# Four linear-attention layers on eight cores: keys from PSUM, one input split a tile, three bank pairs, first two tiles of 256 columns

## The chip, the cores and the metric

The kernel runs on one Trainium2 chip, on all 8 of its cores at once. Every core holds the whole sequence for the first three layers (rolled so that its own 512 tokens lie at a fixed place) and does the same work, so there is no communication. The metric is the device time in microseconds of the slowest core, for the whole program.

## The reference, cut to what matters

The first part of the program is four layers of linear attention with a feed-forward part, over 4096 tokens of 256 features. It is about three quarters of the time and the only part that the change touches.

```
for i in range(4):
    q = x @ Wq[i] + bq[i];  k = x @ Wk[i] + bk[i];  v = x @ Wv[i] + bv[i]
    Q = elu(q) + 1;  K = elu(k) + 1
    KV = sum over tokens of K * v;  Ksum = sum over tokens of K
    V = Q * KV / (Q * Ksum + 1e-6)
    a = gelu(gelu(V @ Wo[i] + bo[i]))
    x = layernorm(a + x)
    x = layernorm(gelu(gelu(x @ W1[i] + b1[i]) @ W2[i] + b2[i]) + x)
```

KV and Ksum are sums over all tokens, so no token's V can be made before the keys and values of every token are there. That splits a layer into a projection stage, a joint (the sums, then the attention of the first tile) and the feed-forward turns. After the four layers come a mixture of experts, a gated scan and a routed feed-forward part, which stay as they are.

## The kernel before, in words

Everything lies with features on the 128 partitions and tokens along the columns. KC = 2 is the number of 128-feature chunks. Each float32 product is made of three matmuls: input and weight are split into a rounded high part and a remainder (low part), and `products` (L107) issues high x high, high x low and low x high. The high part is a cast, the low part a subtraction; of the input in the projection stage the cast is DVE's (`high`, L887) and the subtraction POOL's (L517).

The tokens are cut into NT = 8 tiles of T = 512 columns, in the fourth layer of the windows of 320 and 512 columns that the core needs later (only for the queries and what follows them). A layer has 16 units: `kv` units make keys and values of a tile (24 matmuls), `q` units its queries (12). Each unit makes its own split of the input. The order is kv 0 to 6, q 0, q 1, kv 7, and then in the joint q 2 to 7 between the steps of the first tile's attention.

For a kv unit ACT reads the key bank twice (L616 max(k,0) and L617 max(-k,0)) and takes the exponential (L619). DVE takes one off (L945), adds the positive part from SBUF with a sum over the columns (L949, a pass over two SBUF operands), casts the input of the unit after next (L899), and multiplies with the value bank (L956). POOL makes the low part of the next input and the low part of one piece of the layer's remaining weights (L505), whose high part ACT made (L624). For a q unit the last pass is L965.

When the sums are there (`tot`, L963), `value` (L967) makes V of a tile, chunk by chunk: L976, a reciprocal (L978), L980. ACT rounds it (`v_high`, L628), POOL makes the rest (`v_low`, L524), PE multiplies with Wo (`product_a`), ACT takes two gelus (`gelus_a`), DVE adds x (`sum_a`), PE transposes to tokens (`tokens_a`), DVE takes mean and variance, POOL the power (L219), DVE normalises (L212), PE transposes back (`channels_a`), ACT writes high part and value (`evac_norm_a`, L649 and L650), DVE the low part (`rest_a`, L997).

The feed-forward part runs in turns. Turn j does the feed-forward products of tile j, the attention of tile j + 1, the V of tile j + 2 and the second norm of tile j - 1. In it PE runs n = 0 to 9: `first_product(n)`, `second_product(n - 2)`, and the transposes and the attention product at fixed n (L865). ACT takes the gelus of hidden chunk n (L692, L695), POOL the low part (L560). Every engine has its own written order, and the four orders meet in semaphores: ACT's `v_high` of the next tile's second chunk is the last thing of a turn, ahead of `gelu_f2` of the next turn, and POOL's norm operations stand ahead of the low parts of hidden chunks 2 and 4.

V of all tiles but the second has one buffer. So the V of tile t + 1 waits for the attention product of tile t:

```
                if v != 1:

                    wait(dve, s["wo_mm"], h)
```

## Time and profile before

| what | us |
|---|---|
| median of three runs | 1668.81 |
| the three runs | 1665.73, 1668.81, 1704.72 |
| the profiled execution | 1660.1 |
| its span, slowest core (the cores: 1651.7 to 1658.4) | 1658.4 |

The profiled execution's own time is its span and 1.7 us around it. The three runs are other executions of the same kernel; their median lies 0.5% above the profiled one. The profile gives, for each instruction, engine, line, operands, start and duration. PE is TensorE, PEld its weight loads, DVE VectorE, ACT ScalarE, POOL GpSimd. A matmul's duration includes its passage through the array; what one costs is read from the distance between two starts.

### The profile page before, as it was taken

The page shows a single profiled execution, that of the slowest core. Times are in us where ns is not written, and L with a number is a line of the kernel's source. Part 1 is how long each engine was busy: PE and PEld are TensorE (multiplying, and loading weights), DVE is VectorE, ACT ScalarE, POOL GpSimd, SP SyncE. Part 2 cuts the span into 40 slices and gives each one's busy share as a digit, 9 for nine tenths or more (in the row PEclk, how much of TensorE's full clock was granted, in tenths as well). Part 3 has the DMA queues.
Part 4 walks back from the last instruction along what each step waited for, and adds up shares of the span by engine and source line. Part 5 has one row for each costly group of instructions (what it writes and reads, how often), then busy time and mean ns, then how long its engine had stood idle before and what let it go on. Part 6 is the DMA issues. An engine that isn't in the chain of part 4 may idle for free. (4 is left out here: it accounts for less than half of the span.)

```text
span 1658.4 us, 20912 instructions; the slowest of 8 cores (1651.7 to 1658.4 us)
## 1 busy us (share of the span) xinstructions
PE 1376.6 (83%) x6246; PEld 1098.1 (66%) x6246; DVE 1026.7 (62%) x1700; ACT 911.1 (55%) x1377; POOL 775.5 (47%) x512
## 2 busy tenths in 40 slices
PE   6886999998877999988868999988566799964496
PEld 6664777776655777766647777776465798754274
DVE  5598766743897766644897666626843466746311
ACT  2577556655667566555676556646444676633211
POOL 2563564555563545555544454545423574325111
PEclk9997999999988999999989999999878899977598
DMA  6120000000100000000100000000120433030000
GB/s 199 52 58 1 1 1 1 1 1 1 59 18 1 0 1 1 1 1 13 56 9 1 1 1 1 1 0 25 31 96 1 111 125 103 26 130 1 0 1 13
DMA packets 15796, 47.40 MB, mean 29 GB/s; under 512 B 1204, under 2 KB 6716, under 8 KB 12872
## 3 DMA queue, kind: packets, MB, share of 16 engines
q1 hardware_dynamic: 15688, 46.07, 8.8%
q8 instruction: 54, 0.88, 0.2%
q14 instruction: 54, 0.44, 0.1%
HBM read 45.52 MB, written 0.55 MB: 28 GB/s over the span
## 5 line engine op out<-in xcount | busy, mean ns | idle before, releaser
L560 POOL TENSOR_TENSOR h_l<-hf,h_h 128x512 fp32r<-128x512 f32 (+1 forms) x208 | 276.7, 1336 | 233.2 <-ACT h_h L695 232.9
L692 ACT ACTIVATE hf<-ps,prm 128x512 f32<-128x512 f32 (+1 forms) x208 | 142.8, 687 | 307.1 <-PE ps L124 216.3
L119 PE MATMUL ps<-xa_h,whi 128*128 128x512 f32 x360 | 152.0, 422 | 40.9 <-DVE neg L956 23.1
L119 PE MATMUL ps<-x_h,whi 128*128 128x512 f32 (+1 forms) x416 | 173.0, 416 | 15.5 <-ACT x L650 8.1
L517 POOL TENSOR_TENSOR xa_l<-xcur,xa_h 128x1024 fp32r<-128x1024 f32 (+1 forms) x58 | 145.5, 2514 | 75.5 <-DVE xa_h L899 72.8
L120 PE MATMUL ps<-x_h,wlo 128*128 128x512 f32 (+1 forms) x416 | 165.1, 397 | 0.0
L857 PE MATMUL ps<-h_h,whi 128*128 128x512 f32 (+1 forms) x416 | 164.4, 396 | 0.0
L858 PE MATMUL ps<-h_h,wlo 128*128 128x512 f32 (+1 forms) x416 | 163.2, 393 | 0.0
L120 PE MATMUL ps<-xa_h,wlo 128*128 128x512 f32 x360 | 148.5, 413 | 0.0
L978 DVE RECIPROCAL V<-V 128x512 f32<-128x512 f32 (+1 forms) x44 | 145.1, 3298 | 5.2 <-DVE V L976 0.9
L695 ACT ACTIVATE h_h<-ps,prm 128x512 fp32r<-128x512 f32 (+1 forms) x208 | 142.0, 683 | 0.0
L616 ACT ACTIVATE pos<-ps,prm 128x512 f32<-128x512 f32 (+1 forms) x116 | 79.5, 686 | 102.2 <-PE ps L124 91.4
L861 PE MATMUL ps<-h_l,whi 128*128 128x512 f32 (+1 forms) x416 | 130.8, 396 | 5.8 <-POOL h_l L560 5.7
L124 PE MATMUL ps<-x_l,whi 128*128 128x512 f32 (+1 forms) x416 | 133.0, 402 | 2.4 <-DVE x_l L997 1.4
L124 PE MATMUL ps<-xa_l,whi 128*128 128x512 f32 x360 | 120.0, 416 | 13.8 <-POOL xa_l L517 13.8
L119 PEld LDWEIGHTS ps<-xa_h,whi 128*128 128x128 f32 x360 | 73.6, 204 | 64.9 <-issue 48.9
L119 PEld LDWEIGHTS ps<-x_h,whi 128*128 128x128 f32 x416 | 80.0, 192 | 38.9 <-issue 25.7
L528 POOL TENSOR_TENSOR v_l<-V,v_h 128x512 fp32r<-128x512 f32 (+1 forms) x44 | 63.9, 1456 | 86.2 <-ACT v_h L633 86.2
L124 PEld LDWEIGHTS ps<-x_l,whi 128*128 128x128 f32 x416 | 78.6, 194 | 26.8 <-issue 11.1
L861 PEld LDWEIGHTS ps<-h_l,whi 128*128 128x128 f32 x416 | 76.1, 190 | 30.0 <-issue 15.8
L124 PEld LDWEIGHTS ps<-xa_l,whi 128*128 128x128 f32 x360 | 69.8, 200 | 37.9 <-issue 23.7
L857 PEld LDWEIGHTS ps<-h_h,whi 128*128 128x128 f32 x416 | 80.1, 192 | 16.7
(321 smaller groups left out, 3230.2 us busy)
## 6 DMA issues: line engine op xcount, KB each, us to landing
xcur<-in_wmoe SPq DMA_DIRECT2D x9, 1024.0 KB, 5.2
stage_b<-in_wl SPq DMA_DIRECT2D x16, 320.0 KB, 2.9
wide<-in_wmoe SPq DMA_DIRECT2D x5, 1024.0 KB, 5.0
xt<-in_x SPq DMA_DIRECT2D x8, 512.0 KB, 7.1
stage_b<-in_wl SPq DMA_DIRECT2D x16, 256.0 KB, 2.6
xcur<-in_wf SPq DMA_DIRECT2D x4, 1024.0 KB, 11.1
wide<-in_wmod SPq DMA_DIRECT2D x2, 1536.0 KB, 13.9
stage_a<-in_wl SPq DMA_DIRECT2D x4, 768.0 KB, 5.7
```

What stands on the lines that cost most here:

```text
L119: pe.matmul(out, wh, mh, start=start and i == 0, stop=False)
L120: pe.matmul(out, wl, mh, start=False, stop=False)
L124: mm = pe.matmul(out, wh, ml, start=False, stop=stop and i == k - 1)
L517: pool.tensor_tensor(xa_l[:, i % 2, :, 0:w], xcur[:, :, a:a + w], xa_h[:, i % 2, :, 0:w].bitcast(F32), ALU.subtract).then_inc(s["xa_l_s"], 1)
L560: pool.tensor_tensor(h_l[:, n % R_HH, 0:w], hf[:, n % R_HF, 0:w], h_h[:, n % R_HH, 0:w].bitcast(F32), ALU.subtract).then_inc(s["h_l_s"], 1)
L616: act.activation(pos[:, i % 2, c, 0:w], ps[:, bank, 0:w], ACT.Relu, bias=vec(L, bias, c))
L692: act.activation(hf[:, n % R_HF, 0:w], ps[:, n % R_BANK, 0:w], ACT.Gelu_apprx_tanh, bias=vec(L, "b1", n))
L695: act.activation(h_h[:, n % R_HH, 0:w], ps[:, n % R_BANK, 0:w], ACT.Gelu_apprx_tanh, bias=vec(L, "b1", n)).then_inc(s["h_s"], 1)
L857: pe.matmul(ps[:, 2 + c, 0:w], wh, h_h[:, n % R_HH, 0:w], start=n == 0, stop=False)
L858: pe.matmul(ps[:, 2 + c, 0:w], wl, h_h[:, n % R_HH, 0:w], start=False, stop=False)
L861: mm = pe.matmul(ps[:, 2 + c, 0:w], weight(whi, W_2, n, D, c), h_l[:, n % R_HH, 0:w], start=False, stop=n == FC - 1)
L978: dve.reciprocal(out, out).then_inc(s["rec_s"], 1)
```

## The change

The first three layers now have NL = 9 tiles: two of 256 columns and seven of 512. There is one unit a tile, with one split of the input for keys, values and queries. Units 0 to 5 make all three side by side; units 6 to 8 make keys and values, and their queries follow in the joint. The fourth layer has units of 320, 512, six times 512, and 192 columns, with queries beside the first two. The buffers of the input split are those of the feed-forward part (`slot`), so a layer's first split no longer waits for the last second product of the layer before.

Products take the bank pairs 4, 0, 2 in turn. ACT now reads the key bank once (max(-k,0)) and takes the exponential. DVE adds the bias to the exponential (two instructions of 512 columns), and takes max(k, -bias) from PSUM in the pass that adds and sums. For queries ACT reads the bank a second time, after the exponential. `warm` is a one-element gelu that loads ACT's table ahead of its first use.

```diff
-FULL_TILES = tuple((t * T, T) for t in range(NT))
+TILES = ((0, T // 2), (T // 2, T // 2)) + tuple((t * T, T) for t in range(1, NT))
+NL = len(TILES)
...
+LAST_UNITS = WINDOW_TILES + tuple((a, min(T, N - a)) for a in range(WIN, N, T))
...
-        neg, pos = sb("neg", [P, 2, KC, T]), sb("pos", [P, 2, KC, T])
-        with ExitStack() as first:
-            fb = lambda n, s, dt=F32: first.enter_context(nc.sbuf_tensor(n, s, dt))
-            xa_h, xa_l = fb("xa_h", [P, 2, KC, T], F32R), fb("xa_l", [P, 2, KC, T], F32R)
+        R_NEG = 3
+        neg, pos = sb("neg", [P, R_NEG, KC, T]), sb("pos", [P, KC, T])
...
+        def beside(L):
+            return range(6) if L < LAYERS - 1 else range(len(WINDOW_TILES))
+        def fill(L):
+            return range(6, NL) if L < LAYERS - 1 else range(0)
...
+        def slot(u):
+            if u == 6:
+                return h_h[:, 0:2], h_l[:, 0:2]
+            r = {7: 0, 8: 1}.get(u, (u + 1) % 2)
+            return x_h[:, r], x_l[:, r]
...
+        PRODUCTS = [[(kind, u) for u in range(NL) for kind in ("kvq" if u in beside(L) else "kv")] + [("q", u) for u in fill(L)] for L in range(LAYERS)]
...
+        def bank_of(L, kind, u):
+            if kind == "q" and u in fill(L):
+                return (6, 0, 6)[u - fill(L).start]
+            return (4, 0, 2)[PRODUCTS[L].index((kind, u)) % 3]
...
+        def before_in_banks(L, kind, u):
+            n, bank = PRODUCTS[L].index((kind, u)), bank_of(L, kind, u)
+            same = [p for p in PRODUCTS[L][:n] if bank_of(L, *p) == bank]
+            if same:
+                return read_of(L, *same[-1])
...
                         v_low(L, v, 0)
                     if n == 2 and norm is not None:
-                        pool.wait_ge(s["var_b"], g)
-                        deviation(pool, m, m.rstd_b, m.veps_b, tiles(L)[norm][1]).then_inc(s["rs_b"], 1)
+                        norm_b(L, norm)
                     if n == 4 and attn is not None and j > 0:
                         norm_a(L, attn)
                     pool.wait_ge(s["h_s"], g * FC + n + 1)
                     pool.tensor_tensor(h_l[:, n % R_HH, 0:w], hf[:, n % R_HF, 0:w], h_h[:, n % R_HH, 0:w].bitcast(F32), ALU.subtract).then_inc(s["h_l_s"], 1)
-                    if j == 0 and n == 1:
-                        v_low(L, 1, 1)
-                    if j == 0 and n == 5:
+                    if j == 0 and n in (1, 2):
+                        v_low(L, 1, n - 1)
+                    if j == 0 and n == 6:
                         norm_a(L, attn)
                 if j == 0 and v is not None:
...
+            def negatives(L, kind, u):
+                w, g, bank = units(L)[u][1], g_of(L, u), bank_of(L, kind, u)
+                out, free = neg_of(L, kind, u)
+                bias, mm, done = ("bk", s["k_mm"], s["neg_k"]) if kind == "k" else ("bq", s["q_mm"], s["neg_q"])
+                if free:
+                    act.wait_ge(*free)
                 for c in range(KC):
-                    bank = banks(kind, t) + c
                     act.wait_ge(mm, KC * g + c + 1)
-                    act.activation(pos[:, i % 2, c, 0:w], ps[:, bank, 0:w], ACT.Relu, bias=vec(L, bias, c))
...
+                    act.activation(out[:, c, 0:w], ps[:, bank + c, 0:w], ACT.Relu, bias=vec(L, bias, c, nprm), scale=-1.0).then_inc(done, 1)
+            def exponentials(L, kind, u):
+                w, g = units(L)[u][1], g_of(L, u)
+                out, _ = neg_of(L, kind, u)
+                act.wait_ge(s["neg_" + kind], KC * (g + 1))
+                act.activation(out[:, :, 0:w], out[:, :, 0:w], ACT.Exp, scale=-1.0).then_inc(s["elu_" + kind], 1)
...
+            def positives(L, u):
+                w, g, bank = units(L)[u][1], g_of(L, u), bank_of(L, "q", u)
+                wait(act, s["q_done"], g)
+                for c in range(KC):
+                    act.activation(pos[:, c, 0:w], ps[:, bank + c, 0:w], ACT.Relu, bias=vec(L, "bq", c)).then_inc(s["q_read"], 1)
...
+            def project(L, u):
+                if L and u == 0:
+                    gelu_f2(L - 1, END)
+                keys(L, u)
+                if u < PARTS:
+                    src, at, n = part_of_rest(L, u)
+                    act.wait_ge(stage_b_in[u % SLOTS], 16 * (2 * L + u // SLOTS + 1))
                     act.activation(whi[:, at:at + n], src, ACT.Identity).then_inc(s["high_s"], 1)
-                if close and i == 2:
-                    close[1](L - 1)
+                if L and u == 2:
+                    evac_norm_b(L - 1, END)
+                if u in beside(L):
+                    queries(L, u)
...
+            def gelu_table():
+                act.activation(warm[:], warm[:], ACT.Gelu_apprx_tanh)
...
+                late = fill(L)
+                if late:
+                    queries(L, late[0])
                 v_high(L, 0, 0)
+                if late:
+                    negatives(L, "q", late[1])
+                    exponentials(L, "q", late[1])
                 v_high(L, 0, 1)
-                q(2)
-                high(4)
+                gelu_table()
                 gelus_a(L, 0)
-                q(3)
-                high(5)
-                q(4)
-                v_high(L, 1, 0)
+                if late:
+                    positives(L, late[1])
+                    negatives(L, "q", late[2])
+                    exponentials(L, "q", late[2])
                 evac_norm_a(L, 0)
-                q(5)
+                gelu_table()
...
+                            v_high(L, 1, n - 1)
+                        if n == 3 and fill(L):
+                            positives(L, fill(L)[2])
+                        if n == 4:
                             gelus_a(L, attn)
                     else:
-                        if n == 1 and attn is not None:
+                        if n == (4 if j == 1 else 1) and attn is not None:
```

On PE and DVE (`attention_steps` returns the n of attention product, transposes and transposes back: `{0: (4, 6, 8), 1: (3, 5, 7)}.get(j, (0, 4, 6))`):

```diff
+            def product_of(L, kind, u):
+                free = before_in_banks(L, kind, u)
+                if free:
+                    pe.wait_ge(*free)
+                if kind == "k":
+                    pe.wait_ge(s["xa_h_s"], g_of(L, u) + 1)
...
+                        into(L, "k", u, W_K, c, c == 0).then_inc(s["k_mm"], 1)
+                elif kind == "v":
...
+                        into(L, "q", u, W_Q, c, False).then_inc(s["q_mm"], 1)
...
+            def project(L, u):
+                if u == 0:
+                    wait(pe, s["stage_a_free"], L)
+                product_of(L, "k", u)
+                if L and u == 2:
+                    channels_b(L - 1, END)
+                product_of(L, "v", u)
+                if u in beside(L):
+                    product_of(L, "q", u)
+                if L and u == 0:
+                    tokens_b(L - 1, END)
...
             def prologue(L):
-                fill = list(rest_of_units(L))
-                for i in fill[:3]:
-                    project(L, i, ())
-                pe.wait_ge(s["low_s"], NT * (L + 1))
+                for u in fill(L):
+                    product_of(L, "q", u)
+                pe.wait_ge(s["low_s"], PARTS * (L + 1))
+                pe.wait_ge(s["tot_s"], L + 1)
                 product_a(L, 0)
-                for i in fill[3:5]:
-                    project(L, i, ())
                 tokens_a(L, 0)
                 channels_a(L, 0)
-                for i in fill[5:]:
...
-                at_product, at_tokens, at_channels = (3, 5, 7) if j == 0 else (0, 4, 6)
+                at_product, at_tokens, at_channels = attention_steps(j)
...
+            def high(L, u):
+                (a, w), (hi, _) = units(L)[u], slot(u)
+                if u == 6:
+                    wait(dve, s["w2_mm"], FC * g_of(L, 0))
+                elif u >= 2:
+                    dve.wait_ge(*products_of_unit(L, {7: 3, 8: 4}.get(u, u - 2)))
...
+            def key_value(L, u):
+                g, w = g_of(L, u), units(L)[u][1]
+                e, _ = neg_of(L, "k", u)
+                dve.wait_ge(s["elu_k"], g + 1)
+                for c in range(KC):
+                    k = dve.tensor_scalar(e[:, c, 0:w], e[:, c, 0:w], vec(L, "bk", c), None, ALU.add)
+                k.then_inc(s["plus_s"], 1)
+                dve.wait_ge(s["plus_s"], g + 1)
+                for c in range(KC):
+                    k = dve.scalar_tensor_tensor(out=e[:, c, 0:w], in0=ps[:, bank_of(L, "k", u) + c, 0:w], scalar=vec(L, "bk", c, nprm), in1=e[:, c, 0:w],
+                                                 op0=ALU.max, op1=ALU.add, accum_out=acc[:, c, u:u + 1])
+                k.then_inc(s["kk_s"], 1)
+                dve.wait_ge(s["kk_s"], g + 1)
+                dve.wait_ge(s["v_mm"], g + 1)
+                for c in range(KC):
+                    k = dve.scalar_tensor_tensor(out=e[:, c, 0:w], in0=ps[:, bank_of(L, "v", u) + c, 0:w], scalar=vec(L, "bv", c), in1=e[:, c, 0:w],
+                                                 op0=ALU.add, op1=ALU.mult, accum_out=acc[:, KC + c, u:u + 1])
+                k.then_inc(s["kv_done"], 1)
+            def minus_one(L, u):
+                w, g = units(L)[u][1], g_of(L, u)
+                e, _ = neg_of(L, "q", u)
+                dve.wait_ge(s["elu_q"], g + 1)
+                dve.tensor_scalar(e[:, :, 0:w], e[:, :, 0:w], -1.0, None, ALU.add).then_inc(s["minus_s"], 1)
+            def plus_one(L, u):
+                (a, w), g = units(L)[u], g_of(L, u)
+                e, _ = neg_of(L, "q", u)
+                dve.wait_ge(s["minus_s"], g + 1)
+                dve.wait_ge(s["q_read"], KC * (g + 1))
+                dve.scalar_tensor_tensor(out=Q[:, :, a:a + w], in0=e[:, :, 0:w], scalar=1.0, in1=pos[:, :, 0:w], op0=ALU.add, op1=ALU.add).then_inc(s["q_done"], 1)
+            def query(L, u):
+                minus_one(L, u)
+                plus_one(L, u)
```

In turn 0 DVE now takes `sum_a` and the statistics ahead of the next V, whose first pass (`denominator`) stands before the norm and the rest (`quotient`) behind it.

How the order moves, first on DVE in the middle of the first layer's projection stage. Before, the rows of one kv unit and the start of the next (`neg` holds the exponential, `pos` the positive part, `prm` and `nprm` the biases and their negatives, `wide` the queries):

```order
L945 TENSOR_SCALAR neg<-neg 128x1024
L949 SCALAR_TENSOR_TENSOR neg,acc<-neg,pos 128x512 x2
L899 CAST xa_h<-xcur 128x1024
L956 SCALAR_TENSOR_TENSOR neg,acc<-ps,prm,neg 128x512 x2
L945 TENSOR_SCALAR neg<-neg 128x1024
```

Now, one unit with queries beside the keys:

```order
L931 TENSOR_SCALAR neg<-neg,prm 128x512 x2
L935 SCALAR_TENSOR_TENSOR neg,acc<-ps,nprm,neg 128x512 x2
L941 SCALAR_TENSOR_TENSOR neg,acc<-ps,prm,neg 128x512 x2
L949 TENSOR_SCALAR neg<-neg 128x1024
L956 SCALAR_TENSOR_TENSOR wide<-neg,pos 128x2x512
L910 CAST h_h<-xcur 128x1024
```

The pass with two SBUF operands (L949) became two short passes (L931) and one that reads PSUM (L935); the cast of a later input moved behind the queries.

Second, DVE in the first layer from the end of turn 0 to the statistics of turn 1. Before (`V` is the one buffer, `x_l` the low part that the next turn's first product needs, `f` the sum for the second norm):

```order
L976 TENSOR_SCALAR V<-wide,tot 128x512
L978 RECIPROCAL V<-V 128x512
L980 SCALAR_TENSOR_TENSOR V<-wide,tot,V 128x512
L997 TENSOR_TENSOR x_l<-x,x_h 128x1024
L904 TENSOR_TENSOR f<-f,x 128x1024
L976 TENSOR_SCALAR V<-wide,tot 128x512
L978 RECIPROCAL V<-V 128x512
L980 SCALAR_TENSOR_TENSOR V<-wide,tot,V 128x512
L200 BN_STATS stats_b<-ps 128x6 x4
L204 BN_AGGR mv_b<-stats_b 128x2 x4
L207 TENSOR_SCALAR veps_b<-mv_b 128x4
```

Now:

```order
L214 TENSOR_SCALAR ga<-ps,mv_a,rstd_a 128x256 x2
L996 RECIPROCAL V<-V 128x512
L998 SCALAR_TENSOR_TENSOR V<-wide,tot,V 128x512
L1021 TENSOR_TENSOR x_l<-x,x_h 128x2x256
L990 TENSOR_SCALAR V<-wide,tot 128x512
L996 RECIPROCAL V<-V 128x512
L998 SCALAR_TENSOR_TENSOR V<-wide,tot,V 128x512
L915 TENSOR_TENSOR f<-f,x 128x2x256
L990 TENSOR_SCALAR V<-wide,tot 128x512
L996 RECIPROCAL V<-V 128x512
L998 SCALAR_TENSOR_TENSOR V<-wide,tot,V 128x512
L202 BN_STATS stats_b<-ps 128x6 x2
```

The normalised rows of turn 0's attention tile (L214) now come ahead of the V of tile 2, and `x_l` (L1021) stands between that V's two chunks; the V of tile 3 keeps its place ahead of the second norm's statistics.

Third, POOL in the first layer, from the end of turn 0 (before: from its last low parts) through turn 1:

```order
L560 TENSOR_TENSOR h_l<-hf,h_h 128x512 x2
L528 TENSOR_TENSOR v_l<-V,v_h 128x512 x2
L560 TENSOR_TENSOR h_l<-hf,h_h 128x512 x2
L219 TENSOR_TENSOR rstd_b<-veps_b,minus_half 128x4
L560 TENSOR_TENSOR h_l<-hf,h_h 128x512
L528 TENSOR_TENSOR v_l<-V,v_h 128x512
L560 TENSOR_TENSOR h_l<-hf,h_h 128x512
L219 TENSOR_TENSOR rstd_a<-veps_a,minus_half 128x4
L560 TENSOR_TENSOR h_l<-hf,h_h 128x512 x4
```

Now:

```order
L548 TENSOR_TENSOR v_l<-V,v_h 128x512 x2
L570 TENSOR_TENSOR h_l<-hf,h_h 128x256 x2
L221 TENSOR_TENSOR rstd_b<-veps_b,minus_half 128x2
L570 TENSOR_TENSOR h_l<-hf,h_h 128x256
L548 TENSOR_TENSOR v_l<-V,v_h 128x512
L570 TENSOR_TENSOR h_l<-hf,h_h 128x256
L221 TENSOR_TENSOR rstd_a<-veps_a,minus_half 128x4
L570 TENSOR_TENSOR h_l<-hf,h_h 128x256 x4
L548 TENSOR_TENSOR v_l<-V,v_h 128x512
```

The order is the same, on 256 columns: the power of the second norm (`rstd_b`) stands ahead of the low part of hidden chunk 2, that of the first norm (`rstd_a`) ahead of chunk 4. What moved is PE's side: in turn 1 the attention product stands at n = 3 and not at n = 0.

## Rows read from the trace of the kernel before

**Rows 1.** The page's head: the span.

```profile
span 1658.4 us, 20912 instructions; the slowest of 8 cores (1651.7 to 1658.4 us)
```

**Rows 2.** Busy time by stage: layer two from its projection on, then layer four.

```profile
core 1: us, PE busy (x) PEld busy (x) DVE busy (x) ACT busy (x) POOL busy (x), PEclk, DMA share, GB/s
405.67:475.67 70.00, 58.30 (x244) 44.85 (x244) 58.27 (x94) 45.61 (x65) 42.68 (x20) 0.98 0.13 41
475.67:517.75 42.08, 25.98 (x89) 19.93 (x89) 37.20 (x43) 30.55 (x41) 18.58 (x9) 0.76 0.03 8
517.75:550.46 32.71, 28.90 (x126) 22.72 (x124) 25.15 (x27) 19.53 (x29) 14.96 (x10) 0.95 0.00 1
550.46:764.44 213.98, 203.12 (x952) 159.89 (x952) 124.30 (x220) 123.84 (x195) 111.06 (x82) 0.99 0.00 1
1122.69:1194.56 71.87, 55.43 (x232) 43.60 (x232) 55.93 (x101) 43.31 (x63) 38.47 (x19) 0.94 0.05 15
1194.56:1218.68 24.12, 5.91 (x25) 4.81 (x25) 14.85 (x22) 6.57 (x11) 3.80 (x4) 0.57 0.66 215
```

**Rows 3.** Who waited for whom, of PE, whole span (total, times, longest).

```profile
PE ps L140 <- DVE ga L212: 25.4, 6, 6.1
PE ps L119 <- ACT v_h L633: 24.8, 4, 13.4
PE ps L119 <- DVE neg L956: 23.1, 9, 3.2
```

**Rows 4.** Timeline of DVE and POOL in one kv unit: start, duration.

```profile
448.99 0.68 DVE L899 CAST xa_h<-xcur 128x1024 fp32r<-128x1024 f32 x1
...
449.82 2.41 POOL L517 TENSOR_TENSOR xa_l<-xcur,xa_h 128x1024 fp32r<-128x1024 f32 x1 [1.92 <-DVE xa_h L899]
...
450.27 0.74 DVE L956 SCALAR_TENSOR_TENSOR neg<-ps,prm,neg 128x512 f32<-128x512 f32 x1
...
451.05 1.73 DVE L945 TENSOR_SCALAR neg<-neg 128x1024 f32<-128x1024 f32 x1
...
452.19 1.74 POOL L505 TENSOR_TENSOR wlo<-stage_b,whi 128x512 fp32r<-128x512 f32 x1
...
452.89 1.59 DVE L949 SCALAR_TENSOR_TENSOR neg<-neg,pos 128x512 f32<-128x512 f32 x1
```

**Rows 5.** Groups by form: times, then busy us, mean ns of one.

```profile
L978 DVE RECIPROCAL V<-V 128x512 f32<-128x512 f32 x42 | 140.8, 3353 | 4.7 <-DVE V L976 0.5
...
L619 ACT ACTIVATE neg<-neg 128x1024 f32<-128x1024 f32 x57 | 60.4, 1060 | 4.7
...
L505 POOL TENSOR_TENSOR wlo<-stage_b,whi 128x512 fp32r<-128x512 f32 x16 | 25.7, 1606 | 10.1 <-ACT whi L624 10.1
...
L560 POOL TENSOR_TENSOR h_l<-hf,h_h 128x320 fp32r<-128x320 f32 x8 | 7.2, 915 | 13.0 <-ACT h_h L695 13.0
...
L978 DVE RECIPROCAL V<-V 128x320 f32<-128x320 f32 x2 | 4.3, 2152 | 0.6 <-DVE V L976 0.5
...
L692 ACT ACT_TABLE_LOAD x3 | 3.8, 1283 | 0.1
```

**Rows 6.** Timeline of DVE in the joint of layer two.

```profile
478.75 0.18 DVE L963 TENSOR_REDUCE tot<-acc 128x4 f32<-128x32 f32 x1
...
480.22 3.35 DVE L978 RECIPROCAL V<-V 128x512 f32<-128x512 f32 x1
...
509.54 1.90 DVE L212 TENSOR_SCALAR ga<-ps,mv_a,rstd_a 128x256 f32<-128x256 f32 x4 [1.26 <-POOL rstd_a L219]
```

**Rows 7.** Timeline of PE: two neighbouring matmuls of 512 columns.

```profile
435.69 0.39 PE L120 MATMUL ps<-xa_h,wlo 128*128 128x512 f32 x1
435.92 0.39 PE L119 MATMUL ps<-xa_h,whi 128*128 128x512 f32 x1
```

**Rows 8.** Timeline of PE: two neighbouring matmuls of 256 columns.

```profile
1419.57 0.28 PE L119 MATMUL ps<-gla_h,n_h 128*128 128x256 f32 x1
1419.69 0.28 PE L120 MATMUL ps<-gla_h,n_l 128*128 128x256 f32 x1
```

442 lines of the change are left out of this document (187 added, 255 removed).

## The prediction

> **What bounds the kernel now.** I read the page's head first: a span of 1658.4 us [rows 1]. The profiled execution took 1660.1 us, its span and 1.7 us around it; the sum below is made against that, and the median of the runs shown, 1668.81, lies 8.7 us (0.5%) higher. Then the table of stretches, which cuts layer two where PE changes its stage; layer three repeats it. The projection stage, up to the last value matmul, takes 70.00 us, the joint up to the first feed-forward product 42.08, turn 0 32.71, the seven other turns 213.98: 358.8 in all [rows 2]. Two neighbouring matmuls of 512 columns start 0.23 us apart [rows 7]. The projection stage holds 216 of them, 49.7 us; the joint 72 + 12, 19.3 us; turn 0 108, 24.8 us. So the projection stage loses some 20 us, the joint 23, turn 0 8, while an ordinary turn (108 matmuls and 32 transposes in 213.98 / 7 = 30.6 us) is near PE's own pace. Who waited for whom says the same for PE: for the normalised rows (25.4 us in 6 waits), for the rounded V (24.8 in 4, one of 13.4 in the last layer), for the value pass of DVE, which frees a bank (23.1 in 9) [rows 3].
>
> Why does the value pass come late? In the timeline DVE's L945 starts as soon as the pass before it ends, but takes 1.73 us: POOL's L517 runs from 449.82 to 452.23, and L945 ends 0.55 us after that. Then POOL's L505 takes its turn and L949 ends 0.55 us after it. L956, which reads PSUM, takes 0.74 us while L517 runs [rows 4]. So DVE passes over SBUF alone and POOL's subtractions run one after the other, in alternation. By the Trainium skill (SBUF — State Buffer, Who interferes with whom) DVE with two SBUF inputs or in a two-port mode and GpSimd exclude one another for whole instructions, and a pass with one SBUF input outside those modes does not; the trace agrees. In this alternation a kv unit holds L899 0.6 (its start to the next pass's), the free L945 0.6 (as many columns), L949 2 x 0.6, L517 2.4 and L505 1.3 (an estimate: it has half of L517's columns; its mean of 1.6 holds waits) [rows 4, 5]: 6.1 us against 24 x 0.23 = 5.5 on PE. That is why the stage is slower than PE.
>
> **The projection stage, layers one to three.** The new stage also holds four more queries: 8 x 24 + 5 x 12 matmuls of 512 columns = 58.0 us; the 256-column ones start 0.12 us apart [rows 8], which adds 0.4. The transposes of the layer before are as they were, some 2 us. A unit with queries is 36 x 0.23 = 8.3 us on PE. Its alternating part is two L931 0.7, L949 0.6, L956 1.2, L910 0.6, POOL 2.4 and 1.3: 6.8 us. That fits, but not where it falls. Key bank: the next unit's keys (8.3 us later, so 5.5 us after this unit's last key matmul) wait for L935. From the last key matmul: ACT's pass 0.7 (estimate: as DVE's on 512 columns) and exponential 1.1 [rows 5], 0.2 for semaphores, L931 0.7 (as L945, which has as many columns), L935 twice 0.7, as L956: 4.1 us, if free. But the cast of the next input ends just before L931 may start, POOL takes 2.4 us at once, one L931 follows, then POOL's weight piece 1.3, then the other L931. Followed through unit by unit, this makes a period of 9.5 us where PE wants 8.3: I find waits of 2.6, 1.3 and 1.4 us at units 4, 5 and 6, 1.5 and 0.7 around units 7 and 8, and 2.1 at unit 2 behind the closing of the layer before. Bounds: 0 (the two passes and the casts never collide) to 2.4 us a unit, seven times. Ahead of the first product I expect hardly a wait, since the split no longer waits for h_h. Sum: 60.4 + 9.6 + 2.5 for steps after waits = 72.5, against 70.00: +2.5 a layer, though three queries less stay for later. In layer one, with no closing before it, +0.5.
>
> **The joint.** Counted from the last value matmul. The sums stay at 3.1 us (478.75 against 475.67 [rows 2, 6]). A reciprocal costs 3.353 us on 512 columns and 2.152 on 320 [rows 5], so an estimated 1.75 on 256; with 0.8 us for the two short passes of a chunk and their waits both chunks of V are there at 8.9 and not at 13.6. PE has three queries (8.3 us) in that time, so the wait for the rounded V (24.8 us in four, less the 13.4 of the last layer: 3.8 each [rows 3]) shrinks to an estimated 1. Attention product to 11.1; gelus and sum to 13.3; transposes, statistics, power (1.0, POOL) and norm to 17.5; back and written at 20.0. The norm's chain was 6.1 us of waiting and is 3.7: half of the statistics and of the norm's 1.90 us, the same power (1.26 of idle [rows 6]). So turn 0 starts at 20.0 and not at 42.08, with 3 queries (8.3 us) and 256 columns less in between. The two table loads that `warm` moves off the path are in this (1.283 us each [rows 5]). By the Trainium skill (ScalarE: Activation LUTs, What ACT_TABLE_LOAD costs) a switch costs 2.66 us with its drain; by that the four layers would win up to 11 us more, but in the trace the load and the next gelu follow without a drain, so I use 1.283.
>
> **Turns 0 and 1.** There is one turn more. Turns 0 and 1 together hold 192 matmuls of 256 columns, 23.0 us, the attention products 1.4 + 2.8 (12 matmuls at 0.12 and at 0.23), transposes an estimated 2.6: 29.8 us. I don't expect them in 29.8. Nothing but columns was halved; tiles 2 and 3, whose V is made here, have 512 columns, and DVE does that V (2 x 4.6 us a tile) in turns of 14 and 17 us.
> - End of turn 0. From the start of the transposes back: DVE takes the quotient of tile 2 (3.4 + 0.8), then x_l 0.6, then the second chunk (4.6); ACT's rounding of it 0.6 stands ahead of its gelu_f2 0.9, and DVE's sum 0.7 behind that. 11.7 us until PE has tokens_b; it has 2.6 us of work. 9 us idle, in three pieces. Turn 0 becomes 17.8 us.
> - Turn 1, n = 4. V of tile 3 waits for the attention product of tile 2, which now stands at n = 3. Queued behind that V on DVE are the second norm's statistics; behind those on POOL its power, and behind that the low part of hidden chunk 2, for which PE waits. 4.7 for the V, 1.4 for the statistics of two blocks, 1.0 for the power, 0.7 for the low part (0.9 on 320 columns [rows 5]): 7.8 us, of which PE covers 1.2: 6.6 us idle. ACT waits in the same place with v_high.
> - Turn 1, n = 6. Low part of chunk 4 behind the first norm's power: statistics 2.2, power 1.1, 0.7, less 1.2: 2.8 idle.
> - The rest (gelus to sum 2.1, evac 1.4, x_l 0.5). Turn 1: 35.9 us.
> Joint and two turns: 20.0 + 17.8 + 35.9 = 73.7, and 1.0 for steps after waits. Before, joint and turn 0 were 74.79 [rows 2].
>
> **Clock.** The granted clock was 0.98 in the projection stage, 0.76 in the joint, 0.95 in turn 0, and 0.57 in the joint of layer four, where PE is busy 5.91 of 24.12 us [rows 2]: idle stretches take it from 2.4 to 1.2 GHz, and work after them goes at half pace. The new joint and turns are busy 40 of 74 us, with waits of 6 us. At 0.76, 74 us hold 35 us at half pace; some 25 us of PE's work in them are on the path. Bounds 0 and +12 a layer; I take +4, near the lower one since most of the slow work falls into waits for DVE. So 78.7 against 74.79: +3.9. The norm of a 256-column tile gives back 0.9 in turn 2.
>
> **Layer four.** No 256-column tiles. Its projection stage and sums take 71.87 us [rows 2] for 192 + 20 matmuls' worth, 49 us. Two splits go, keys are lighter on the shared way (5.1 us a unit, with L931 in L949's place, against 5.5 on PE), the first wait goes, and the last unit has 192 columns, so that its chain to the sums is 1.7 us shorter: I get 62.5, -9. Joint -1 (table load), turn 0 +2 (attention one step later). -8.
>
> **Sum.** Layers two and three 2 x (2.5 + 3.9 - 0.9) = 11.0; layer one 0.5 + 3.0 = 3.5; layer four -8. Together +6.5: 1666.6 us for an execution like the profiled one, 1675 on the median's level. Waits that turns 0 and 1 add eat what the joint saves.
>
> **Rivals.**
> 1. The waits are shorter. POOL's and DVE's passes don't meet in the projection stage (-7 a layer), and those at the end of turn 0 and at n = 4 are half as long (-8), with less lost to the clock. For it: DVE and POOL both have free time in every stretch [rows 2]. Against: the three chains are fixed by order, each row of them is in the trace. 3 x -14 + 6.5 = -35: 1633. 0.17.
> 2. Slower: the clock. From the first wait of the joint until turn 2 PE stays mostly at 1.2 GHz, as in layer four's joint (0.57). Then a feed-forward step of 256 columns takes 2.9 us and not 1.4, and is itself the longest chain. It decides if the granted clock of these 74 us is under 0.65: +15 and not +4 a layer, +33: 1708. 0.14.
> 3. DVE's two new passes are blocked in every unit, the fourth layer's too: 1.2 us a unit more, +15: 1690. 0.12.
> 4. The change does not do what it says in layer four: the stage was held by ACT and the chain to the bank, and the splits were hidden. +8: 1683. 0.07.
> The forecast itself has 0.50, with a range of its own of 1655 to 1695.
>
> **Chances.** This measurement tells about 2% from no change, that is under 1635 or over 1702. Faster: most of rival 1 and a tail, 0.15. Slower: more than half of rival 2, tails of 3 and the forecast, 0.15. Same 0.70. The range 1636 to 1706 leaves out half of rival 1 and part of rival 2.
>
> **What would show it.** Right: the joint of layer two about 20 us up to the first x_h product; a PE wait near 6 us ahead of transposes of f in turn 1 and one near 6.6 for a POOL low part of h; turns 0 and 1 together above 50 us; tensor-scalar passes L931 of up to 2.7 us; layer four 8 us shorter. Wrong: turns 0 and 1 under 42 us, or a projection stage under 66; then the kernel is faster. A granted clock under 0.65 in them makes it slower.

## The result, and the profile after

The changed kernel takes 1707.5 us (median of five runs) against 1665.7 of the kernel before in the same session: a ratio of 1.025, 95% interval 1.022 to 1.028. It is slower. In some executions the cores of one die show a lower clock and the time is some per cent longer; every ratio here is of the executions without that, and where a profile shows it (r6 to r8), cores of the other die are read. The forecast was no change, 1675 us in a range up to 1706; the time lies outside. The profiled execution took 1704.0 us, with this head (of before: [rows 1]).

```profile
span 1702.5 us, 22272 instructions; the slowest of 8 cores (1696.5 to 1702.5 us)
```

The spans differ by 44.1 us. To see in which layer, I cut both traces at the same two events: DVE's reduction to `tot` in each layer (the sums), and the last gelu of a layer's hidden chunks. "To the sums" is the projection stage with the closing of the layer before; "from the sums" is the joint and the turns. In layer one it counts from the start of the span.

| us | layer 1 | layer 2 | layer 3 | layer 4 |
|---|---|---|---|---|
| before, to the sums | 120.3 | 77.1 | 76.8 | 75.8 |
| after | 134.0 | 85.0 | 81.3 | 69.3 |
| difference (forecast) | +13.7 (+0.5) | +8.0 (+2.5) | +4.5 (+2.5) | -6.6 (-9) |
| before, from the sums | 281.4 | 281.7 | 281.4 | 69.0 |
| after | 287.3 | 289.5 | 288.0 | 73.1 |
| difference (forecast) | +5.8 (+3.0) | +7.8 (+3.0) | +6.5 (+3.0) | +4.1 (+1) |

What follows the layers differs by 0.3. So 26 us were lost ahead of the sums and 20 behind them in three layers, and layer four gave 2.4 back instead of 8.

The table of stretches, at the cuts of [rows 2]: layer one's projection stage and joint, then layer two's projection stage, joint, turn 0, turn 1 and the seven other turns.

```profile
core 3: us, PE busy (x) PEld busy (x) DVE busy (x) ACT busy (x) POOL busy (x), PEclk, DMA share, GB/s
49.50:131.33 81.83, 69.74 (x288) 56.99 (x289) 54.63 (x103) 44.10 (x66) 31.83 (x18) 0.90 0.18 55
131.33:152.56 21.23, 12.33 (x58) 9.23 (x56) 16.13 (x30) 16.45 (x26) 2.26 (x3) 0.85 0.00 1
425.09:503.60 78.51, 67.70 (x305) 54.91 (x304) 56.37 (x116) 46.82 (x70) 31.48 (x18) 0.91 0.14 41
503.60:524.83 21.23, 12.42 (x58) 9.21 (x56) 16.10 (x30) 16.47 (x26) 2.24 (x3) 0.84 0.00 1
524.83:543.97 19.14, 15.85 (x117) 15.38 (x117) 13.23 (x17) 13.04 (x29) 9.37 (x11) 0.91 0.00 0
543.97:589.90 45.93, 27.29 (x132) 25.43 (x133) 23.88 (x35) 14.26 (x29) 11.30 (x13) 0.63 0.00 1
589.90:799.40 209.50, 202.48 (x944) 159.52 (x945) 122.57 (x215) 123.18 (x196) 108.82 (x82) 0.99 0.00 1
```

The joint fell from 42.1 to 21.2 us, as it should. The projection stage takes 78.5 us, for 70.0 before and 72.5 forecast, with a granted clock of 0.91 where it was 0.98. Joint and turns 0 and 1, to be compared with [rows 2]'s joint and turn 0 (74.8), take 86.3, and turn 1 ran at 0.63.

Who waited for whom, of PE (of before: [rows 3]):

```profile
PE ps L121 <- DVE neg L935: 37.4, 21, 4.6
PE ps L135 <- DVE f L915: 32.1, 7, 5.8
PE ps L865 <- POOL h_l L570: 30.0, 18, 6.7
PE ps L142 <- DVE ga L214: 24.3, 8, 4.8
```

The largest entry is new: the key bank, freed by L935. What holds it up is best seen in layer one's unit 1, in the timelines of DVE, POOL and PE:

```profile
61.63 4.03 DVE L931 TENSOR_SCALAR neg<-neg,prm 128x256 f32<-128x256 f32 x2 [0.16 <-ACT neg L628]
65.76 0.48 DVE L935 SCALAR_TENSOR_TENSOR neg<-ps,nprm,neg 128x256 f32<-128x256 f32 x1
...
61.62 2.35 POOL L538 TENSOR_TENSOR x_l<-xcur,x_h 128x1024 fp32r<-128x1024 f32 x1 [4.33 <-DVE x_h L910]
63.93 1.58 POOL L528 TENSOR_TENSOR wlo<-stage_b,whi 128x640 fp32r<-128x640 f32 x1
...
66.92 0.77 PE L121 MATMUL ps<-x_h,whi 128*128 128x512 f32 x1 [4.61 <-DVE neg L935]
67.48 0.63 PE L122 MATMUL ps<-x_h,wlo 128*128 128x512 f32 x1
67.91 0.63 PE L121 MATMUL ps<-x_h,whi 128*128 128x512 f32 x1
```

The row of 4.03 us is two instructions. The same two by their durations (shortest, median, longest, in ns), and then all 72 of the span:

```profile
L931 DVE TENSOR_SCALAR neg<-neg,prm x2: 1618/2056/2493, 61.6 to 64.0; 128x256 f32<-128x256 f32 x2
L931 DVE TENSOR_SCALAR neg<-neg,prm x72: 315/504/2609, 55.1 to 1232.0; 128x512 f32<-128x512 f32 x56, 128x256 f32<-128x256 f32 x12, 128x320 f32<-128x320 f32 x2, 128x192 f32<-128x192 f32 x2
```

Read them together: two short passes (0.88 us for two of 512 columns that wait for nothing) became 4.03 us, about the length of both POOL subtractions. The first pass waited out one of them (2.49 us), the second the other (1.62 us). This is the alternation of the forecast, and no single L931 took more than the 2.7 us named there. The unit has 256 columns, but POOL's work beside it is that of the next, full one. L935 then frees the bank, PE has stood for 4.6 us, and its next matmuls start 0.43 us apart instead of 0.23: the lower level of the clock.

The second place, turn 1 of layer two (PE, then DVE, then POOL):

```profile
553.58 1.09 PE L135 MATMUL ps<-ident,f 128*128 128x128 f32 x4 [5.76 <-DVE f L915]
570.24 0.76 PE L865 MATMUL ps<-h_l,whi 128*128 128x256 f32 x2 [6.69 <-POOL h_l L570]
...
581.03 0.77 PE L865 MATMUL ps<-h_l,whi 128*128 128x256 f32 x2 [2.14 <-POOL h_l L570]
...
562.47 0.49 DVE L990 TENSOR_SCALAR V<-wide,tot 128x512 f32<-128x512 f32 x1 [9.41 <-PE ps L126]
563.06 3.35 DVE L996 RECIPROCAL V<-V 128x512 f32<-128x512 f32 x1
...
567.19 0.75 DVE L202 BATCH_NORM_STATS2 stats_b<-ps 128x6 f32<-128x256 f32 x2
...
568.71 0.69 POOL L221 TENSOR_TENSOR rstd_b<-veps_b,minus_half 128x2 f32<-128x2 f32 x1 [14.38 <-DVE veps_b L209]
569.37 0.72 POOL L570 TENSOR_TENSOR h_l<-hf,h_h 128x256 fp32r<-128x256 f32 x1
```

DVE waited 9.4 us until PE had done the attention product, made 4.7 us of V, then the statistics; POOL's power and the low part followed, and PE stood 6.7 us.

The third is the clock. Two waits of the same kind, in layer two and in layer three, and the matmuls behind each:

```profile
461.13 0.77 PE L121 MATMUL ps<-x_h,whi 128*128 128x512 f32 x1 [3.06 <-DVE neg L935]
461.70 0.63 PE L122 MATMUL ps<-x_h,wlo 128*128 128x512 f32 x1
462.12 0.63 PE L121 MATMUL ps<-x_h,whi 128*128 128x512 f32 x1
...
823.61 0.47 PE L121 MATMUL ps<-x_h,whi 128*128 128x512 f32 x1 [1.31 <-DVE neg L935]
823.92 0.39 PE L122 MATMUL ps<-x_h,wlo 128*128 128x512 f32 x1
824.15 0.39 PE L121 MATMUL ps<-x_h,whi 128*128 128x512 f32 x1
```

Starts 0.43 us apart behind the first (1.2 GHz), 0.23 behind the second (2.4 GHz). Taking each start-to-start distance less the pace at the higher level (0.232, 0.120 and 0.109 us for 512, 256 and 128 columns) and less the waits, I get three parts for each stretch of layer two, and for layer one's projection stage. The last part also holds one longer step beside each wait, 0.1 to 0.4 us; steps at about twice the pace alone make 5.8 of the 7.2 us in layer two's new projection stage, and 7.4 of the 10.3 in turn 1.

| stretch, us | PE's own pace | waits | lower clock |
|---|---|---|---|
| layer 1, projection, before / after | 52.9 / 58.6 | 7.7 / 12.1 | 5.0 / 10.8 |
| projection, before / after | 54.6 / 60.4 | 11.6 / 10.8 | 3.7 / 7.2 |
| joint, before / after | 18.5 / 10.8 | 16.1 / 8.8 | 7.5 / 2.0 |
| turn 0, before / after | 27.0 / 13.8 | 3.8 / 3.3 | 2.2 / 1.9 |
| turn 1, after | 16.8 | 18.6 | 10.3 |

The 54.6 us show that my cut of before was one unit late: the stretch to 475.67 holds 228 matmuls and not 216, since q 2 ends it and the last value matmul stands 12 earlier; the joint of before holds 12 less than I counted. The sum over both stretches is not touched by that.

### The profile page after: what moved, and what is told of

Read it like the earlier page. It is cut to its first block and busy times, and to the rows that moved or that the text cites. A ratio compares the mean times of both kernels' runs of the same rounds, so it can differ in the third digit from the quotient of the medians.

```text
span 1702.5 us, 22272 instructions; the slowest of 8 cores (1696.5 to 1702.5 us)
## 1 busy us (share of the span) xinstructions
PE 1399.6 (82%) x6702; PEld 1143.9 (67%) x6702; DVE 1004.4 (59%) x1801; ACT 885.8 (52%) x1423; POOL 697.1 (41%) x527
## 5 line engine op out<-in xcount | busy, mean ns | idle before, releaser
L121 PE MATMUL ps<-x_h,whi 128*128 128x512 f32 (+2 forms) x824 | 327.8, 401 | 58.2 <-DVE neg L935 30.6
L570 POOL TENSOR_TENSOR h_l<-hf,h_h 128x512 fp32r<-128x512 f32 (+2 forms) x232 | 276.5, 1197 | 225.9 <-ACT h_h L719 225.9
L716 ACT ACTIVATE hf<-ps,prm 128x512 f32<-128x512 f32 (+2 forms) x232 | 149.1, 643 | 325.5 <-PE ps L126 207.0
L122 PE MATMUL ps<-x_h,wlo 128*128 128x512 f32 (+2 forms) x824 | 314.5, 385 | 0.0
L126 PE MATMUL ps<-x_l,whi 128*128 128x512 f32 (+2 forms) x824 | 250.9, 388 | 8.3 <-POOL x_l L538 4.2
L122 PEld LDWEIGHTS ps<-x_h,wlo 128*128 128x128 f32 x824 | 169.2, 205 | 23.7
L861 PE MATMUL ps<-h_h,whi 128*128 128x512 f32 (+2 forms) x464 | 174.4, 379 | 0.0
L862 PE MATMUL ps<-h_h,wlo 128*128 128x512 f32 (+2 forms) x464 | 173.2, 377 | 0.0
L996 DVE RECIPROCAL V<-V 128x512 f32<-128x512 f32 (+2 forms) x50 | 155.6, 3112 | 4.9
L719 ACT ACTIVATE h_h<-ps,prm 128x512 fp32r<-128x512 f32 (+2 forms) x232 | 148.3, 639 | 0.0
L865 PEld LDWEIGHTS ps<-h_l,whi 128*128 128x128 f32 x464 | 84.8, 196 | 51.8 <-issue 36.9
L931 DVE TENSOR_SCALAR neg<-neg,prm 128x512 f32<-128x512 f32 (+3 forms) x72 | 79.0, 1139 | 38.9 <-ACT neg L628 38.9
## 6 DMA issues: line engine op xcount, KB each, us to landing
xcur<-in_wf SPq DMA_DIRECT2D x4, 1024.0 KB, 11.3
```

The source lines that it names most:

```text
L121: pe.matmul(out, wh, mh, start=start and i == 0, stop=False)
L122: pe.matmul(out, wl, mh, start=False, stop=False)
L126: mm = pe.matmul(out, wh, ml, start=False, stop=stop and i == k - 1)
L570: pool.tensor_tensor(h_l[:, n % R_HH, 0:w], hf[:, n % R_HF, 0:w], h_h[:, n % R_HH, 0:w].bitcast(F32), ALU.subtract).then_inc(s["h_l_s"], 1)
L716: act.activation(hf[:, n % R_HF, 0:w], ps[:, n % R_BANK, 0:w], ACT.Gelu_apprx_tanh, bias=vec(L, "b1", n))
L719: act.activation(h_h[:, n % R_HH, 0:w], ps[:, n % R_BANK, 0:w], ACT.Gelu_apprx_tanh, bias=vec(L, "b1", n)).then_inc(s["h_s"], 1)
```

## The experiments

Sixteen kernels, each an edit of the changed kernel. Ratios are to the kernel before, from runs on the same chip in turns. "To" and "from the sums" add up the first three layers as in the table above. The last four columns are of the profiled execution's slowest core, for r6 to r8 of cores 5, 6 and 7; the changed kernel has there 296.9, 302.2 and 300.1 us to the sums and 863.8, 862.3 and 861.4 from them. One core can't carry a difference of a few us: over the eight cores of the changed kernel the columns run from 296.5 to 302.2 and from 861.4 to 866.7. Where the argument hangs on less, I give the mean of the eight.

| run | ratio (95%) | span | to the sums | from the sums | layer 4 |
|---|---|---|---|---|---|
| before | 1 | 1658.4 | 274.1 | 844.6 | 144.8 |
| the change | 1.025 (1.022 to 1.028) | 1702.5 | 300.2 | 864.7 | 142.4 |
| r1_room | none formed | 1680.0 | 299.5 | 843.5 | 141.5 |
| r2_sumfirst | 1.027 (1.025 to 1.029) | 1703.4 | 301.1 | 865.2 | 141.5 |
| r3_pospsum | 1.015 (1.014 to 1.017) | 1684.7 | 282.8 | 864.8 | 141.6 |
| r4_tail | 1.054 (1.052 to 1.056) | 1749.8 | 305.1 | 909.3 | 140.1 |
| r5_roompos | 1.001 (0.998 to 1.004) | 1663.6 | 283.0 | 843.5 | 142.2 |
| r6_busy | 1.022 (1.017 to 1.027) | 1696.4 | 297.4 | 860.9 | 142.7 |
| r7_noload | 1.031 (1.027 to 1.035) | 1704.6 | 294.6 | 872.3 | 142.5 |
| r8_nolow | 1.023 (1.019 to 1.026) | 1687.8 | 290.9 | 863.6 | 139.1 |
| r9_oldkeys | 1.013 (1.011 to 1.016) | 1677.9 | 275.8 | 867.9 | 138.8 |
| r10_late | 1.027 (1.024 to 1.030) | 1703.5 | 298.1 | 866.4 | 142.7 |
| r11_possum2 | 0.999 (0.997 to 1.002) | 1661.4 | 280.7 | 842.9 | 141.5 |
| r12_posl4 | 1.001 (0.999 to 1.004) | 1661.2 | 282.3 | 844.1 | 139.4 |
| r13_oldroom | 0.997 (0.996 to 0.999) | 1654.5 | 277.0 | 842.8 | 139.0 |
| r14_oldroombusy | 0.995 (0.992 to 0.998) | 1652.2 | 274.9 | 839.2 | 138.7 |
| r15_best | 0.995 (0.993 to 0.996) | 1650.3 | 276.1 | 842.5 | 136.1 |
| r16_bestbusy | 0.991 (0.990 to 0.993) | 1642.0 | 276.4 | 833.6 | 136.4 |

**r1: a buffer of its own for the V of tile 3.**

```diff
-            return x1[:, 1] if t == 1 else V
+            return x1[:, 1] if t == 1 else neg[:, 0] if t == 3 else V
...
-                if v != 1:
+                if v == 3:
+                    dve.wait_ge(s["q_done"], g_of(L, END) + 1)
+                elif v != 1:
                     wait(dve, s["wo_mm"], h)
```

> The V of tile 3 is written into the first buffer of neg, which nothing uses in the turns, so it no longer waits for the attention product of tile 2. Theory A (waits placed by the written orders, and a stretch at the lower granted clock behind each): the wait of 6.7 us for a low part h_l in turn 1 goes in three layers, and 2 to 3 us of half-pace matmuls behind it: about 9 us a layer, 27 in all, about 1680 us against 1707 for the changed kernel (ratio to the kernel before 1.009). Rival B (DVE itself is the bound in turn 1): the wait comes back at another place, for f, for the first norm or for the rounded V, and less than 3 us a layer are won (ratio above 1.018).

From the sums, 21 us of 864.7 went, all of what the change had lost there; the profiled execution took 1681.6 us. A second run like it took 1686.6 us, and no ratio was formed; r5 and r13 hold the same edit. The wait of 6.7 us is gone from the chain of waits:

```profile
PE ps L865 <- POOL h_l L570: 12.6, 18, 3.1
```

Theory A holds, with 22.5 us of span in place of 27: a wait of 3.1 us is left at hidden chunk 4.

**r2: the sum for the second norm first.** DVE takes `sum_b(L, 0)` ahead of `value(L, v, 1)` in turn 0, ACT `gelu_f2` ahead of `v_high(L, 2, 1)`:

```diff
+                    if fill(L):
+                        sum_b(L, 0)
                     if v is not None:
                         value(L, v, 1)
                     return
```

> In the first three layers the sum for the second norm of tile 0 and the two gelus before it stand ahead of the second chunk of the V of tile 2, on DVE and on ACT. Theory A: the wait of 5.8 us ahead of the transposes of f in turn 1 falls under 1 us, and the rounded V of tile 2 is waited for about 1 to 2 us instead: 4 to 6 us a layer, 15 in all with the clock (ratio 1.016). Rival B: V then comes so late for the attention product at n = 3 that the whole wait moves there, and the time stays within 5 us of the changed kernel's (ratio 1.022 to 1.028).

Rival B: nothing won. In layer two the wait for f fell to 0.5 us, and PE then waited in the next place, since ACT's rounding of V now stands ahead of hidden chunk 0's gelu:

```profile
554.99 0.55 PE L121 MATMUL ps<-x_h,whi 128*128 128x256 f32 x1 [4.76 <-ACT h_h L719]
```

**r3: max(k, 0) from PSUM ahead of the exponential.** DVE writes it to the idle `ga` and frees the bank there; the sum with the exponential comes later, over two SBUF operands:

```diff
+                for c in range(KC):
+                    dve.wait_ge(s["neg_k"], KC * g + c + 1)
+                    k = dve.tensor_scalar(ga[:, c, 0:w], ps[:, bank_of(L, "k", u) + c, 0:w], vec(L, "bk", c), 0.0, ALU.add, ALU.max)
+                k.then_inc(s["k_pos"], 1)
                 dve.wait_ge(s["elu_k"], g + 1)
+                dve.wait_ge(s["k_pos"], g + 1)
                 for c in range(KC):
-                    k = dve.tensor_scalar(e[:, c, 0:w], e[:, c, 0:w], vec(L, "bk", c), None, ALU.add)
...
+                    k = dve.scalar_tensor_tensor(out=e[:, c, 0:w], in0=e[:, c, 0:w], scalar=0.0, in1=ga[:, c, 0:w],
+                                                 op0=ALU.add, op1=ALU.add, accum_out=acc[:, c, u:u + 1])
```

> DVE makes max(k, 0) from PSUM right behind ACT's first pass, and the sum with the exponential runs over two SBUF operands afterwards, so a key bank no longer waits for the exponential, for L931 or for POOL. Theory A: the waits for L935 (8.5 to 10.8 us a layer) and the half-pace matmuls behind them (7.2 us in layer two) mostly go: 10 to 12 us in each of the first three layers, 3 in the fourth, about 1672 us (ratio 1.004). Rival C (the shared way of DVE and POOL is simply full): DVE's late passes delay the value bank instead, the waits are as long under another name, and less than 3 us a layer are won (ratio above 1.018).

To the sums 17.4 us less, from the sums nothing: between the two theories. Layer one won 10, layer two 5.5, layer three 2. Theory A is right in kind and too large: some 8 us of other waits a layer remain, behind the closing and for the low part of the input, and only where the key waits had been near 3 us (layers one and two) did half-pace matmuls go with them.

**r4: the two tiles of 256 columns last.**

```diff
-TILES = ((0, T // 2), (T // 2, T // 2)) + tuple((t * T, T) for t in range(1, NT))
+TILES = tuple((t * T, T) for t in range(NT - 1)) + ((N - T, T // 2), (N - T // 2, T // 2))
```

> The two tiles of 256 columns stand last in each of the first three layers and not first; all else is as in the changed kernel. Theory H (halving costs where a V of 512 columns is made in a turn of 256): the joint is longer again by some 20 us, but turns 0 and 1 lose their waits of 5.8, 6.7 and 2.1 us and the clock behind them; each layer is about 8 us shorter than in the changed kernel, 24 in all (ratio 1.011). Rival G (the short joint is worth what the turns lose): each layer is 5 us or more longer than in the changed kernel (ratio above 1.034).

Theory H falls, and by far: 45 us slower from the sums than the change. In layer two the joint grew by 15 us, and turns 0 and 1, now full, kept their waits (longest for f: 7.1 us); they took 84.8 us, where the same two full turns take 63.4 before the change. So the new orders of turns 0 and 1 cost time at any width, and with these orders the halved tiles are better at the front. What halving is worth with the old orders, no run shows.

**r5: r1 and r3 together.**

> The two edits that won time, together: the V of tile 3 in a buffer of its own, and max(k, 0) from PSUM ahead of the exponential. If the two losses lie in different stages and do not hide one another (theory A), the gains add: 22 us and 18 us off the changed kernel's span of 1702, about 1662 (ratio 1.001). Rival: a wait that one removes comes back in the other's stage, through the phase of the chain or the clock, and the sum is over 1670.

1663.6 us, and the columns are those of r3 and of r1. The losses are separate.

**r6: matmuls that nobody reads, in the waits.**

```diff
+                    keep_busy(22, x_h[:, 1, 0, 0:256])
                 pe.wait_ge(s["y2_s"], g + 1)
...
+                    keep_busy(6, slot(u)[0][:, 0, :])
                 if free:
                     pe.wait_ge(*free)
```

> As the changed kernel, with matmuls that nobody reads while PE waits: 6 of 512 columns ahead of the key products of tiles 3 to 6 (1.4 us at full pace), and 22 of 256 columns ahead of the transposes of f in turn 1 (2.6 us at full pace, 4.7 at half). They fit into waits that are there. Theory K (the lower clock behind a wait comes from PE standing still in it): the half-pace matmuls behind these waits go, 4 to 6 us in the layer whose projection stage has waits near 3 us, 2 us in turn 1 of each layer, and nothing is lost elsewhere: about 10 us in all (ratio 1.019). Rival L (the lower clock is PE's load over a longer time, or something that idle time has no part in): the added matmuls are lost time, the granted clock is the same or lower, and the kernel is 5 us or more slower than the changed one (ratio above 1.029).

Not decided by time: the interval holds both no change and 14 us. Rival L is hard to keep, as some 9 us a layer of added matmuls cost nothing (the mean span of cores 4 to 7 is 1693.7 us, for 1698.9 in the changed kernel); but the gain is not shown. r14 asks again at a better place.

**r7: without the early table loads in the joint** (both calls of `gelu_table()` go).

> Without the two one-element gelus in the joint, so that the first gelu of the attention and the first of turn 0 load their table themselves. By the term of the prediction (1.283 us a load, two in each joint, on the path) each of the four layers gets 2.6 us longer, 10 us in all (ratio 1.031). Rival: the loads lay beside waits for DVE, and less than 3 us is lost in all (ratio under 1.027).

The ratio is 0.0055 above the change's, about 9 us, but the two intervals overlap. From the sums it is 10.0 us more than on the same core of the changed kernel, 2.8 to 4.0 in each of the first three layers, and 9.5 on the mean of the eight cores; layer four shows none of it. (To the sums this core has 7.6 us less, though nothing was edited there: the spread between cores again.) The edit moves seven loads and not eight, since layer four's second early gelu finds its table loaded. Layer two, core 6:

```profile
513.01 1.28 ACT L673 ACT_TABLE_LOAD   x1 [1.88 <-PE ps L126]
514.30 0.84 ACT L673 ACTIVATE ga<-ps,prm 128x256 f32<-128x256 f32 x2
```

Six loads in three layers for 10 us is 1.7 us each, more than the 1.283 of the load; whether the clock makes the rest is not shown.

**r8: less for POOL in the projection stage.** It leaves out part of the low parts of Wo, W1 and W2 in layers two to four.

```diff
-                pool.tensor_tensor(wlo[:, at:at + n], src, whi[:, at:at + n].bitcast(F32), ALU.subtract).then_inc(s["low_s"], 1)
+                n = 1 if L else n
+                pool.tensor_tensor(wlo[:, at:at + n], src[:, 0:n], whi[:, at:at + n].bitcast(F32), ALU.subtract).then_inc(s["low_s"], 1)
```

> In layers two to four POOL subtracts one column and not 512 or 640 of each piece of the weights Wo, W1 and W2, so that part of their low parts is left out. Theory P (in the projection stage a DVE pass waits out each POOL subtraction, and the key bank's chain runs through such a pass): the first L931 of a unit is no longer followed by a blocked one, the waits for L935 fall from 10.8 us to under 5 in layer two, and layers two and three are 5 to 8 us shorter each (ratio 1.016). Rival Q (the chain to the key bank is bound by ACT's two passes and the exponential, and POOL is beside it): the waits for L935 change by less than 1 us a layer (ratio above 1.023).

To the sums, layers two to four are 5.3, 6.2 and 3.1 us shorter than on the same core of the changed kernel; layer one, where nothing was left out, is not. The waits for the pass that frees the key bank (here L936) fell from 36.8 us there to

```profile
PE ps L121 <- DVE neg L936: 26.1, 16, 4.6
```

Theory P in kind: POOL's subtractions reach PE through a DVE pass. The time doesn't confirm its size: the ratio of 1.023 is not the 1.016 expected, and its interval overlaps that of the change. How much of the new key path's price the subtractions make is not told either; no run has the old path with less work for POOL.

**r9: the old key path, the rest of the change kept.** ACT reads the key bank twice again and frees it:

```diff
             def keys(L, u):
...
                 negatives(L, "k", u)
+                wait(act, s["kk_s"], g)
+                for c in range(KC):
+                    act.activation(ga[:, c, 0:w], ps[:, bank_of(L, "k", u) + c, 0:w], ACT.Relu, bias=vec(L, "bk", c)).then_inc(s["pos_k"], 1)
                 exponentials(L, "k", u)
...
-                    k = dve.tensor_scalar(e[:, c, 0:w], e[:, c, 0:w], vec(L, "bk", c), None, ALU.add)
...
+                    k = dve.scalar_tensor_tensor(out=e[:, c, 0:w], in0=e[:, c, 0:w], scalar=0.0, in1=ga[:, c, 0:w],
+                                                 op0=ALU.add, op1=ALU.add, accum_out=acc[:, c, u:u + 1])
```

> As the changed kernel, but the keys are made as before the change: ACT reads the key bank twice, the second time for max(k, 0), and frees it so; DVE adds the two SBUF halves. Nothing else is undone. Theory A (the bank's chain through the exponential and a blocked DVE pass is what the new key path costs): the waits for L935 go, ACT has 8.3 us of passes in a unit that takes PE 8.3 us, and the first three projection stages are 4 to 8 us shorter each: ratio 1.010 to 1.018. Rival M (ACT is the engine that the new path had to relieve): PE waits for ACT in every unit with queries, 1 us or more each, and the kernel is no faster than the changed one (ratio above 1.024).

To the sums 275.8 us against 300.2, and 274.1 before: undoing this one part gives back nearly all that the projection stages had lost. Of the waits for DVE to free a bank, 6.4 us for the value pass are left in the whole span:

```profile
PE ps L121 <- DVE neg L942: 6.4, 12, 1.0
```

In layer two's stage the granted clock is 1.00, and ACT is busy 58.0 of 74.7 us (the columns are those of the table of stretches):

```profile
417.08:491.75 74.67, 68.14 (x329) 54.75 (x327) 58.76 (x108) 57.96 (x93) 33.31 (x18) 1.00 0.15 43
```

PE has no wait over 0.15 us for ACT in it. The gain is above the 4 to 8 us expected a layer only in layer one (10.5; 8.7 and 5.3 in the others), and rival M is out.

**r10: POOL's weight pieces one unit later.**

```diff
-                if u:
-                    split_rest(L, u - 1)
+                if u >= 2:
+                    split_rest(L, u - 2)
+                if u == END:
+                    split_rest(L, PARTS - 1)
```

> As the changed kernel, but POOL makes the low part of the first piece of the weights in unit 2 and not in unit 1, all others one unit later, the last two in unit 8. Theory P (in the units of 256 columns a DVE pass has to wait out two POOL subtractions of full size, 4.0 us in layer one): L931 of unit 1 falls to about 2.4 us, the first wait for L935 in layer one from 4.6 to about 3 us, and layer one is 1.5 to 4 us shorter; the others within 2 us: ratio 1.023. Rival: the two added at the end delay the sums and the joint by 1.6 us in each layer, and the kernel is 3 us slower (ratio 1.027).

No gain, and the expected step did not happen: the two L931 of unit 1 (here L933) still took 4.04 us. What stands beside it is the piece behind the subtraction for tile 2; moved by one unit, the first piece stands there in place of the second. The ratio is the rival's 1.027, but its interval holds the change's 1.025 too, so what the pieces cost at the end is not told.

**r11: r5 with the sum first and ACT's rounding behind hidden chunk 1.**

> Both edits that won time, and the sum for the second norm of tile 0 ahead of V's second chunk, as tried alone before, but with ACT's rounding of that chunk behind the gelus of hidden chunk 1 and not ahead of those of chunk 0 (there PE had waited 4.8 us for h_h). Theory A: the wait of 5.7 us for f goes and the rounded V is waited for 1 to 2 us: 3 to 4 us a layer, about 1652 us (ratio 0.995). Rival B (the chain of V on DVE takes the gain back at another place): within 3 us of the two edits alone (ratio 1.000 to 1.003).

In layer two turn 0 became 5 us shorter and turn 1 4.5 us longer. Rival B again: V stands in DVE's queue ahead of the statistics, wherever the sum is.

**r12: r5 with the old steps in layer four's turn 0** (3, 5, 7 and not 4, 6, 8).

> Both edits that won time, and in turn 0 of layer four the attention product, the transposes and the transposes back again at n = 3, 5 and 7. Theory: turn 0 of layer four took 28.7 us against 24.7 before and gets 2 to 4 us back (ratio 0.999). Rival: the V of tile 1 is what is late there, the product waits for it, and the time doesn't change (1.001).

Layer four 2.8 us shorter, 139.4 us. The ratio can't tell it.

**r13 to r16: what is left when both losses are mended.** r13 is r1 with r9. r14 adds matmuls that nobody reads in the joint:

```diff
                 product_a(L, 0)
+                if fill(L):
+                    keep_busy(8)
                 tokens_a(L, 0)
+                if fill(L):
+                    keep_busy(16)
                 channels_a(L, 0)
+                if fill(L):
+                    keep_busy(10)
```

r15 is r13 with r12's steps, r11's order, and in turn 1 `measure_b` ahead of the V of tile 3; r16 is r15 with r14's matmuls.

> Keys made as before the change (ACT reads the bank twice) and the V of tile 3 in a buffer of its own; all else as in the changed kernel. If the new key path and that wait are two separate losses, 24.6 and 22.5 us come off the changed kernel's span of 1702.5: 1655 us, ratio 0.998. If they share something (the clock, or the phase in which a layer starts), less comes off: ratio above 1.003.

> As r13, with matmuls that nobody reads in the joint of the first three layers: 8, 16 and 10 of 256 columns ahead of the transposes, the transposes back and turn 0's first product, in waits of 2.2, 3.7 and 2.3 us. Theory K (the lower clock comes from PE standing still): turn 0's first product starts at the higher level, its 18 matmuls take 0.12 and not 0.23 us each, and each of the three layers is 1.5 to 2 us shorter: 5 us in all (ratio 0.003 under r13's). Rival L: the first products of turn 0 stay at half pace, and the time is r13's or up to 3 us longer, by what the added matmuls overrun the waits.

> As r13, and: the old places of the attention's steps in turn 0 of layer four; the sum for the second norm of tile 0 ahead of V's second chunk on DVE, with ACT's rounding of it and POOL's low part of it behind hidden chunk 1; and in turn 1 the statistics of the second norm ahead of the V of tile 3. Expected: 2 us from layer four, and 2 to 4 us a layer from turns 0 and 1, since POOL's power for the second norm no longer stands behind 9 us of V on DVE: about 1645 us, ratio 0.992. Rival: the V of tile 2 for the attention product takes the gain back as in r11, and the ratio is within 0.002 of r13's.

> r15 and the matmuls that nobody reads of r14. r14 was 0.0026 under r13 in its ratio, r15 0.0028. If the gains lie at different places (the start of turn 0; the end of turn 0 and layer four) they add: ratio 0.992. If they use the same slack, 0.9945.

r13: 24.6 + 22.5 us were expected off, 48.0 came off; it is faster than the kernel before, if by 0.3% only. That is the strongest run of all: two edits take back the whole loss. It also shows what is left of the change. On the mean of the eight cores the first three layers take 275.9 us to the sums and 842.7 from them, for 274.2 and 842.6 before, and only layer four is shorter, 138.6 for 144.9. r14 shows the clock by itself. The first product of turn 0 in layer two, first r13, then r14:

```profile
501.23 0.55 PE L121 MATMUL ps<-x_h,whi 128*128 128x256 f32 x1 [2.28 <-ACT x L686]
501.58 0.41 PE L122 MATMUL ps<-x_h,wlo 128*128 128x256 f32 x1
501.79 0.41 PE L121 MATMUL ps<-x_h,whi 128*128 128x256 f32 x1
```

```profile
498.26 0.36 PE L121 MATMUL ps<-x_h,whi 128*128 128x256 f32 x1 [1.09 <-ACT x L686]
498.45 0.29 PE L122 MATMUL ps<-x_h,wlo 128*128 128x256 f32 x1
498.58 0.28 PE L121 MATMUL ps<-x_h,whi 128*128 128x256 f32 x1
```

0.21 us apart there, 0.12 here, where PE had worked on in its waits. On the slowest core it is 3.6 us less from the sums and 2.3 in the span; the two ratios' intervals overlap. The slowest cores are different ones each time, so for steps of this size the means of eight cores say more:

| mean of eight cores, us | span | to the sums | from the sums | layer 4 |
|---|---|---|---|---|
| r13_oldroom | 1652.5 | 275.9 | 842.7 | 138.6 |
| r14_oldroombusy | 1647.3 | 276.2 | 837.1 | 138.3 |
| r15_best | 1646.2 | 276.3 | 838.9 | 136.4 |
| r16_bestbusy | 1638.3 | 275.7 | 832.2 | 136.4 |

r14 has 5.6 us less from the sums, for 5 expected: theory K, at a place where no later wait takes it back. r15 has 2.2 less in layer four, as its theory says, and 3.8 in the turns of three layers, of 6 to 12 expected: the rival takes back the larger part. r16 has 10.5 less from the sums, for 5.6 + 3.8, and its ratio of 0.991 (0.990 to 0.993) holds the 0.992 that the sum of both gives. The two gains add.

## Why the prediction was wrong

The spans differ by 44.1 us and the forecast by 6.5. The 37.6 between them are 13.2 in layer one's projection stage, 7.5 in those of layers two and three, 11.1 in the joints and turns of these layers, 5.5 in layer four and 0.3 behind. The waits were right in their sums, but for layer one's. The step that failed first is the price of the clock behind them: "2.5 for steps after waits" in each projection stage, and "+4" in the joint and turns. It was 10.8 and 7.2 us in two of the three projection stages, and 14.1 in layer two's joint and turns. The second is layer one's "+0.5", which started from another layer's stage.

**Layer one.** The forecast's "in layer one, with no closing before it, +0.5" was taken from layer two's stage of 70.00 us. Layer one had no closing before the change either: its stage was 65.6 us (51.60 to 117.18). This slip makes 4.4 of the 13.2 us. The clock makes 8.3 (10.8 us, for 2.5 in the forecast), the waits 2.5 (12.1 for 9.6, the one of 4.6 behind unit 1's passes among them), and 2.1 come back because the stage starts earlier. PE's own pace was as forecast.

**The projection stage of layers two and three.** The walk through the units was right in its sum: PE's own pace 60.4 as said, waits 10.8 and 11.3 us for 9.6, alternation of DVE and POOL as said, and no L931 longer than 2.61 us for 2.7. The mis-sized term is the last, "2.5 for steps after waits": it was 7.2 us in layer two and 2.1 in layer three. I had given the clock little here, as it had been 0.98 [rows 2]; there had been waits of this size before, two near 3 us in layer two, but fewer. Not all half-pace time is lost: the changed kernel's cores 0 and 4, whose layer two takes 81.9 and 82.0 us to the sums, are only 3 us shorter there than the others. What the prediction did not ask is whether these waits were needed: r9 shows that with the old key path none of the waits for L935 is there, and 24 us go.

**Turns 0 and 1.** The waits were right: 5.8 us for the transposes of f (about 6 said), 6.7 for the low part (6.6), 2.1 at chunk 4 (2.8). In all, PE's pace and waits make 72.1 us of joint and two turns where I had 74.7. The mis-sized term is the clock: +4 said, 14.1 measured (9.7 before, in joint and turn 0). The turns after came out 4.5 us shorter than before, and not 0.9. r1 shows that the longest of the waits was avoidable: a second buffer took back all that had been lost from the sums.

**Layer four.** -6.6 to the sums for -9, and +4.1 behind them for +1, of which r12 gives 2.8 back: the attention's steps at 4, 6 and 8 suit a turn of 256 columns, not one of 320. To the sums the forecast called the new keys lighter on the way that DVE and POOL share; r9, with the old ones, takes 65.8 us there for 69.3, which is -10.0 against before. So here too it was the key path.

**The table loads.** The term was eight loads of 1.283 us, 10.3 in all. The change moves seven of them, 9.0 us, and r7 loses about 9, though not where the term puts it: 10 in three layers and nothing in the fourth. By the Trainium skill (ScalarE: Activation LUTs, What ACT_TABLE_LOAD costs) a switch takes 2.66 us with its drain, which makes an estimated 18.6 us for the seven. The trace doesn't agree: in r7 the gelu starts 0.01 us behind a load of 1.28 us, and the next load 0.08 us behind the pass before it.

**Rivals.** Of the two that ended slower, rival 2 (the clock) had the right kind of cause. Its price came, 14.1 us of lower clock in layer two for its 15, but not by its sign: the granted clock of joint and turns 0 and 1 was 0.74 over all (0.84, 0.91 and 0.63) and not under 0.65, and it named the joint and turns only, where 10.8 and 7.2 us more of it lay in projection stages. Rival 3 (L931 blocked in every unit) was true in part: in layer two in three of nine units, in layer three in six. The errors, 13, 7.5, 11 and 5.5 us, all have one sign, and I had treated them as independent. Three of them come from the same habit: a price taken from an undisturbed stretch of before, for work that now stands behind waits.

## What to carry to other kernels

A pass moved from one engine to another must be priced by what stands between the producer's last write and the buffer's release, not by the engines' busy times: here DVE had time (busy 56.4 of 78.5 us), but the new release went through an exponential and a pass that waits out another engine's. When tiles are halved, look for the work beside them that isn't: a reciprocal on 512 columns in a turn of 256, a full subtraction beside a half unit. And take each layer's baseline from its own rows, and count the clock behind every wait that is added.

## What I had not expected of the hardware

- A pass cut in two can be held twice: the two L931 of one unit waited out one POOL subtraction each (2.49 and 1.62 us for passes of 256 columns). They free the bank only together.
- Matmuls that nobody reads, in a wait, cost nothing that r6 and r14 can show, and behind them the starts are 0.12 us apart and not 0.21. In the joint they gave 5.6 us in three layers (r14, mean of eight cores); ahead of turn 1's waits the gain stayed within the noise (r6).
- Cores of one program fall into different patterns of the same stage, many waits of 1.3 to 1.7 us at full pace or a few near 3 us with half-pace matmuls behind, and these differ by 3 us of 82. A gain of this size needs all eight cores, not the slowest alone.
